# The layer norm's reciprocal root moves to GpSimd as a power, and three softmax and LSTM steps move up

## The chip, the cores and the metric

The kernel runs on one core of a Trainium2 chip. A core has TensorE (PE in the profile, with its weight loads as PEld), VectorE (DVE), ScalarE (ACT), GpSimd (POOL) and SyncE (SP, which here only issues DMAs). The engines run their own instruction streams and wait for each other through semaphores. The metric is the device time of one execution in microseconds (us).

## The reference

The input is x, 32 batches of 256 nodes with 128 features, an adjacency matrix adj (256 x 256) and an edge list of 256 edges (src, dst). Two stages follow each other, each inside a residual layer norm:

```python
h = relu(adj @ (x @ Wg0 + bg0)); h = relu(adj @ (h @ Wg1 + bg1))
for p in 1..4:                      # an LSTM over windows of p nodes; its last state
    h[:, p-1::p] = lstm_last(windows of p nodes of h)          # replaces the window's last node
x1 = layernorm(x + h)               # (v - mean) / sqrt(var + 1e-5)
Xq = x1 @ W_lin.T;  Xv = x1 @ W_val.T          # 4 heads of 32
e = einsum(leaky_relu(Xq[src] + Xq[dst], 0.2), a) + log(adj[src, dst] + 1e-8)
attn = softmax of e over the edges with the same src
out = layernorm(x1 + segment_sum(attn * Xv[dst], src) @ W_out.T)
```

## The kernel before, in words

Nothing sets the order but the program: each engine has one hand-written stream, and each step waits on counting semaphores. The 32 batches go in 16 pairs (NK = 16). Four stages follow each other.

The **first** stage computes the two graph convolutions, pair by pair, into `hT_hi` and `hT_lo` (a value split in two parts for TensorE).

The **LSTM** stage runs 33 steps in the order of the table ORDER; step n is a window length p, a job and a position s. For each step TensorE makes up to four gates (I, G, F, O; eight PSUM banks), ScalarE applies sigmoid or tanh to each (`activate(n, g)`, line 591), VectorE forms the cell (`new_cell`, lines 825 to 834), ScalarE takes its tanh (`tanh_cell`, line 575), and VectorE multiplies it with gate O (`new_state`, line 860), writes the high part back to `hT_hi` or `h_rec_hi` (lines 863 and 866) and then the low part (`low_state`, lines 875 and 878). The first three steps (EARLY = 3) are written out by hand on every engine. Steps 0 to 3 have p = 1; step 4 is the first with p = 2 and reads the state that step 2 wrote.

The **graph** stage runs i = 0, 1, ... with a pipeline of eight depths over the pairs. For pair r: TensorE transposes the states (`rows_of`, line 1198); VectorE adds x (`y`, line 961), takes statistics (line 985) and mean and variance (`mv`, line 998); ScalarE takes the root (`std`, line 664), VectorE its reciprocal (`rstd`, line 966), GpSimd the product of minus mean and rstd for two of the four groups of rows (`shift`, line 482); ScalarE (line 659) and VectorE (line 979) each normalise two groups into `x1`; ScalarE and GpSimd split x1 (`x1_hi` line 648, `x1_lo` line 491); TensorE gathers the rows of the edges' ends (tile `gather`), ScalarE and VectorE split them (`both_hi`, `both_lo`, lines 654 and 990), TensorE makes the queries (tile `lin_hi`) and values, ScalarE copies them (lines 638 and 640), VectorE applies the leaky ReLU (`lr`, line 971) and TensorE makes the scores (tile `head_raw`).

The softmax over edges is done for half of the batches at a time (h = 0, 1), with edges along the free axis: `row_scores` (VectorE, line 917), `turn_scores` (TensorE transposes, line 1253), `maxima` (VectorE scans, lines 924 to 927), `exponentials` (ScalarE, line 631), `exp_sums` (VectorE scans, lines 933 to 936), `reciprocals` and `weights` (VectorE, lines 939 and 942), `turn_weights` (TensorE, line 1260), `attn_of` (VectorE, line 949). Half 0 is threaded into iterations 15 to 19 of the graph stage.

The **rows** stage, r = 0, 1, ..., begins with iteration 19 of the graph stage. For pair r: GpSimd weights the values (`vs`, line 502; pairs 8 to 15 need half 1 of the softmax), TensorE sums over the edges (tile `scatter`, called y below), ScalarE copies (`yt`, line 673), TensorE multiplies with W_out (tiles `lin_raw`, `yt`; called o below), VectorE adds x1 (`z`, line 1015), takes statistics (1029), mean and variance (1042); ScalarE the root (line 690), VectorE its reciprocal (1023) and `shift` (1035), ScalarE normalises (`res`, line 685) and SyncE stores. In row r the engines work on different pairs: TensorE on y of pair r-1 and o of pair r-3, ScalarE on yt of pair r-2, then res of pair r-6, then the root of pair r-4; VectorE on pair r-4. Half 1 of the softmax is threaded into rows 3 to 8 of that stage, ScalarE's exponential at row 5.

ScalarE's functions come in tables, and a change of table is an instruction of its own in the trace (ACT_TABLE_LOAD): Ln, Sqrt, Exp, Sqrt, Exp, Sqrt from the end of the LSTM on.

## Time and profile before

| | us |
|---|---|
| three timed executions | 492.95, 493.63, 492.57; median 492.95 |
| the profiled execution, its own time | 490.76 |
| its span, from the first to the last instruction | 488.9 |

| engine | busy us | share of the span |
|---|---|---|
| TensorE matmul | 454.9 | 93% |
| VectorE | 356.6 | 73% |
| ScalarE | 310.2 | 63% |
| GpSimd | 107.5 | 22% |

The stages by the trace: first to about 89 us, LSTM to 341, graph to 428 and rows to the end at 488.9. The busy share is a mean over stages with different limits, and a busy TensorE can be one that runs at half its clock, so it is read with the granted clock and with what ended each wait.

### The profile page before, as it was taken

To read this page: it belongs to the slowest core of one execution; us is meant where nothing else is said; L and a number is where in the kernel's file an instruction comes from. 1 tells how busy PE (TensorE), PEld (TensorE's weight loads), DVE (VectorE), ACT (ScalarE), POOL (GpSimd) and SP (SyncE) were. 2 spreads that over 40 slices of the span, in tenths; PEclk is the share of its full clock that TensorE was granted. 3 is DMA by queue.
4 is the path that set the end of the run, shared out by engine and by line. 5 is a ranking of instruction groups with operands and counts; after the bars stand their busy time and mean duration, and the time that the engine had idled before them with its cause. 6 is when DMAs were issued, how large, how long until landed. Compare 5 with 4: busy or idle time off the path is not lost.

```text
span 488.9 us, 7313 instructions
## 1 busy us (share of the span) xinstructions
PE 454.9 (93%) x2410; PEld 385.5 (79%) x2410; DVE 356.6 (73%) x730; ACT 310.2 (63%) x464; POOL 107.5 (22%) x135
## 2 busy tenths in 40 slices
PE   5999999979999999999999999996699999897991
PEld 5998987757777877878899777874489898796991
DVE  3777788676687867867687687646797776739885
ACT  4666665757657667555565654445587878545797
POOL 4445473100000000000001222101354333231420
PEclk9999999999999999999999999999599999998897
DMA  5522210000000000000000000000221200001123
GB/s 199 190 66 49 58 46 21 1 0 0 1 0 1 1 0 1 1 1 0 0 1 1 1 0 1 0 1 1 86 73 58 66 22 1 1 1 44 64 108 129
DMA packets 8445, 15.86 MB, mean 32 GB/s; under 512 B 1504, under 2 KB 1888, under 8 KB 8160
## 3 DMA queue, kind: packets, MB, share of 16 engines
q1 hardware_dynamic: 8352, 15.49, 9.6%
q8 instruction: 16, 0.26, 0.2%
q14 instruction: 13, 0.11, 0.1%
q0 software_dynamic: 64, 0.00, 0.0%
HBM read 11.29 MB, written 4.19 MB: 32 GB/s over the span
## 4 chain that ended last, share of the span: by engine, by line
PE 68%; DVE 12%; issue 8%; ACT 6%; POOL 3%; DMA 1%; DVEq 0%; ACTq 0%; POOLq 0%; SPq 0%
PE ps L1060 67%; ACT res L685 1%; PE ps L1198 1%; ACT hT_hi L559 1%; DVE stat L1029 1%; ACT gate L591 1%; DVE x L1015 1%; POOL x_lo L431 1%; DVE h L765 1%; DVE z_lo L759 1%; DVE rden L939 1%; DVE mv L1042 1%; DMA adjT_raw<-in_adjT 1%; DMA out<-res 1%; POOL x_lo L491 1%
## 5 line engine op out<-in xcount | busy, mean ns | idle before, releaser
L591 ACT ACTIVATE gate<-ps,bias_gate 128x1024 f32<-128x1024 f32 (+1 forms) x115 | 119.3, 1087 | 54.7 <-PE ps L1060 53.8
L1060 PE MATMUL ps<-hT_hi,wl_hi 128*128 128x512 f32 (+1 forms) x230 | 73.2, 400 | 3.0 <-DVE hT_hi L866 2.8
L1060 PE MATMUL ps<-hT_hi,wl_lo 128*128 128x512 f32 (+1 forms) x230 | 73.2, 400 | 0.0
L1060 PE MATMUL ps<-hT_lo,wl_hi 128*128 128x512 f32 (+1 forms) x230 | 69.1, 400 | 0.0
L860 DVE TENSOR_TENSOR gate<-gate,tanh_c 128x1024 f32<-128x1024 f32 (+1 forms) x31 | 39.1, 1261 | 40.6 <-ACT tanh_c L575 39.5
L474 POOL TENSOR_TENSOR h_whole<-hT_hi,hT_lo 128x1024 f32<-128x1024 f32 x6 | 15.0, 2508 | 230.1 <-PE ps L1060 230.1
L1060 PEld LDWEIGHTS ps<-hT_hi,wl_hi 128*128 128x128 f32 x230 | 42.8, 190 | 14.6 <-DVE hT_hi L866 3.2
L1060 PEld LDWEIGHTS ps<-hT_lo,wl_hi 128*128 128x128 f32 x230 | 43.6, 191 | 11.2
L1060 PEld LDWEIGHTS ps<-hT_hi,wl_lo 128*128 128x128 f32 x230 | 43.3, 190 | 11.0
L575 ACT ACTIVATE tanh_c<-cell 128x1024 f32<-128x1024 f32 (+1 forms) x24 | 24.6, 1023 | 38.0 <-DVE cell L825 21.0
L1060 PE MATMUL ps<-h_rec_hi,wl_hi 128*128 128x512 f32 (+1 forms) x128 | 38.5, 382 | 0.1
L1060 PE MATMUL ps<-h_rec_hi,wl_lo 128*128 128x512 f32 (+1 forms) x128 | 38.4, 381 | 0.0
L827 DVE TENSOR_TENSOR gate<-gate 128x1024 f32<-128x1024 f32 (+1 forms) x16 | 19.4, 1212 | 22.4 <-ACT gate L591 22.4
L1060 PE MATMUL ps<-h_rec_lo,wl_hi 128*128 128x512 f32 (+1 forms) x128 | 35.6, 380 | 0.0
L1060 PE MATMUL ps<-scatter,vs 128*128 128x256 f32 x128 | 32.6, 400 | 0.0
L1060 PEld LDWEIGHTS ps<-h_rec_hi,wl_hi 128*128 128x128 f32 x128 | 23.7, 188 | 5.3 <-DVE h_rec_hi L863 0.5
L431 POOL TENSOR_TENSOR x_lo<-xs,x_hi 128x512 fp32r<-128x512 f32 x16 | 20.7, 1291 | 32.3 <-ACT x_hi L536 32.2
L1060 PEld LDWEIGHTS ps<-h_rec_hi,wl_lo 128*128 128x128 f32 x128 | 23.8, 188 | 4.5
L1060 PEld LDWEIGHTS ps<-h_rec_lo,wl_hi 128*128 128x128 f32 x128 | 23.7, 188 | 4.4
L1060 PEld LDWEIGHTS ps<-scatter,vs 128*128 128x128 f32 x128 | 24.4, 201 | 3.1
L553 ACT ACTIVATE h<-h 128x512 f32<-128x512 f32 x16 | 10.1, 632 | 25.2 <-DVE h L765 25.2
L502 POOL TENSOR_TENSOR vs<-values,attn 128x512 f32 (+1 forms) x16 | 16.8, 1055 | 38.6 <-PE ps L1060 23.3
(157 smaller groups left out, 976.0 us busy)
## 6 DMA issues: line engine op xcount, KB each, us to landing
xs<-in_x SPq DMA_DIRECT2D x32, 256.0 KB, 2.6
out<-res SPq DMA_DIRECT2D x14, 256.0 KB, 2.0
wl_raw<-in_WihT SPq DMA_DIRECT2D x1, 1024.0 KB, 4.7
wl_raw<-in_WhhT SPq DMA_DIRECT2D x1, 1024.0 KB, 5.5
out<-res_last SPq DMA_DIRECT2D x2, 256.0 KB, 2.0
adjT_raw<-in_adjT SPq DMA_DIRECT2D x1, 256.0 KB, 2.6
layers_raw<-in_layers SPq DMA_DIRECT2D x1, 192.5 KB, 3.8
lin_raw<-in_linear SPq DMA_DIRECT2D x1, 192.0 KB, 2.2
```

Source lines behind the costliest of these rows:

```text
L431: nc.gpsimd.tensor_tensor(x_lo[par][:, :, :, :], xs[par][:, :, :, :], x_hi[par][:, :, :, :].bitcast(F32), ALU.subtract).then_inc(x_split, 1)
L474: nc.gpsimd.tensor_tensor(whole, hi.bitcast(F32), lo.bitcast(F32), ALU.add).then_inc(sum_ready, 1)
L491: nc.gpsimd.tensor_tensor(x1_lo[par][:, :, :], x1[:, bass.ds(i - 2, 1)].rearrange("p k g d -> p (k g) d"), x1_hi[par][:, :, :].bitcast(F32 ...
L502: nc.gpsimd.tensor_tensor(vs[par][:, :, :].rearrange("p g (h d) -> p (g h) d", h=NH), values[:, bass.ds(i, 1)].rearrange("p k g (h d) -> p ...
L553: nc.scalar.activation(h1[par][:, :], h1[par][:, :], ACT.Relu).then_inc(h1_ready, 1)
L559: nc.scalar.activation(hT_hi[:, :, bass.ds((i - 4) * 2, 2)].rearrange("f t b -> f b t"), ps_h2[par].rearrange("f (b t) -> f b t", b=2), AC ...
L575: nc.scalar.activation(flat(tanh_c[par], st), flat(cell_of(st, par), st), ACT.Tanh).then_inc(tanh_ready, 1)
L591: nc.scalar.activation(flat(gate[g][par], st), ps[:, 2 * g:2 * g + len(st["parts"]), 0:st["nw"] * HB], GATE_FUNC[g], bias=bias_gate[:, st[ ...
L685: last = nc.scalar.activation(to[:, g, :], x1[:, at, g, :].rearrange("p k d -> p (k d)"), ACT.Identity, bias=shift[par][:, g:g + 1], scale ...
L827: nc.vector.tensor_tensor(gg, gi, gg, ALU.mult).then_inc(in_gate, 1)
L860: nc.vector.tensor_tensor(go, go, th, ALU.mult).then_inc(h_ready, 1)
L1060: return nc.tensor.matmul(out_, lhsT, rhs, start=start, stop=stop, skip_group_check=True)
```

## The change

GpSimd takes over the reciprocal root of the graph stage: it adds epsilon to the variance and raises the sum to the power -0.5 (a tensor_tensor with a tile of -0.5), ahead of the shift that it already makes. ScalarE's root and VectorE's reciprocal leave that stage; those of the rows stage stay. The tanh of step 2 moves ahead of step 3's gates I and G on ScalarE. On TensorE, at the end of the graph stage, the transposes of the first softmax's weights move behind that iteration's scores, queries and values, and the scores of pair 15 are made with those of pair 14, one iteration earlier; VectorE's copy of the first softmax's weights (`attn_of`) goes from iteration 19 to 20. The second softmax's steps move up by one or two rows on VectorE, TensorE and ScalarE.

```diff
@@ -114,6 +114,7 @@
     eps_ln = sb("all", "eps_ln", [P, 1])
+    minus_half = sb("all", "minus_half", [P, 2 * JT])
     table_load = sb("all", "table_load", [P, 1])
@@ -411,6 +412,7 @@
         nc.gpsimd.memset(ident[:, :], 0.0).then_inc(iotas, 1)
+        nc.gpsimd.memset(minus_half[:, :], -0.5).then_inc(consts, 1)
         nc.gpsimd.iota(iota_i[:, :], pattern=[[1, T]], base=0, channel_multiplier=0).then_inc(iotas, 1)
@@ -450,7 +452,7 @@
         pool.wait_ge(ends_in, 32)
-        pool.wait_ge(consts, 3)
+        pool.wait_ge(consts, 4)
         link(nc.gpsimd.tensor_copy(ends_c[:, :, :], ends_ci[:, :, :]))
@@ -474,14 +476,6 @@
         def graph(i, par):
-            if valid(i - 1):
-
-                pool.wait_ge(rstd_ready, i)
-                ge(pool, x1_scalar, i - 2)
-                for g in range(ACT_GROUPS):
-                    last = nc.gpsimd.tensor_scalar(shift[1 - par][:, g:g + 1], mv[1 - par][:, g, 0:1], rstd[1 - par][:, g:g + 1], -1.0,
-                                                   ALU.mult, ALU.mult)
-                last.then_inc(g_shift, 1)
             if valid(i - 2):
@@ -490,6 +484,19 @@
                                         x1_hi[par][:, :, :].bitcast(F32), ALU.subtract).then_inc(x1_split, 1)
+            if valid(i):
+
+                pool.wait_ge(mv_ready, i + 1)
+                ge(pool, x1_ready, i - 1)
+                ge(pool, x1_scalar, i - 1)
+                nc.gpsimd.tensor_scalar(std[par][:, :], mv[par][:, :, 1], EPS_LN, None, ALU.add).then_inc(std_ready, 1)
+                pool.wait_ge(std_ready, i + 1)
+                nc.gpsimd.tensor_tensor(rstd[par][:, :], std[par][:, :], minus_half[:, :], ALU.pow).then_inc(rstd_ready, 1)
+                pool.wait_ge(rstd_ready, i + 1)
+                for g in range(ACT_GROUPS):
+                    last = nc.gpsimd.tensor_scalar(shift[par][:, g:g + 1], mv[par][:, g, 0:1], rstd[par][:, g:g + 1], -1.0,
+                                                   ALU.mult, ALU.mult)
+                last.then_inc(g_shift, 1)
@@ -608,6 +615,7 @@
         activate(2, GATE_O)
+        tanh_cell(2)
         for n in range(EARLY, NS):
@@ -615,7 +623,7 @@
-                if g == GATE_G and st["s"] == 0:
+                if g == GATE_G and st["s"] == 0 and n > EARLY:
                     tanh_cell(n - 1)
@@ -659,12 +667,9 @@
                 last.then_inc(x1_scalar, 1)
-            if valid(i):
-                act.wait_ge(mv_ready, i + 1)
-                nc.scalar.activation(std[par][:, :], mv[par][:, :, 1], ACT.Sqrt, bias=eps_ln[:, :]).then_inc(std_ready, 1)
         def rows(i, par):
-            if isinstance(i, int) and i == 5:
+            if isinstance(i, int) and i == 4:
                 exponentials(1)
@@ -960,17 +965,13 @@
                                         xs[par][:, :, :, :].rearrange("p b j d -> p (b j d)"), ALU.add).then_inc(y_ready, 1)
-            if valid(i - 1):
-                dve.wait_ge(std_ready, i)
-                ge(dve, x1_scalar, i - 2)
-                nc.vector.reciprocal(rstd[1 - par][:, :], std[1 - par][:, :]).then_inc(rstd_ready, 1)
             if valid(i - 6):
...
                                                in1=qs[par][:, :, :], op0=ALU.mult, op1=ALU.max).then_inc(lr_ready, 1)
-            if i == SHIFT_AT + 3:
+            if i == SHIFT_AT + 4:
                 attn_of(0)
@@ -1006,7 +1007,7 @@
         def rows(i, par):
-            if isinstance(i, int) and i == 8:
+            if isinstance(i, int) and i == 7:
                 attn_of(1)
@@ -1041,7 +1042,7 @@
                 last.then_inc(zmv_ready, 1)
-            for at, part in ((3, row_scores), (4, maxima), (5, exp_sums), (6, reciprocals), (6, weights)):
+            for at, part in ((2, row_scores), (3, maxima), (3, exp_sums), (4, reciprocals), (4, weights)):
                 if isinstance(i, int) and i == at:
@@ -1198,6 +1199,19 @@
+        def scores_of(r):
+
+            pe.wait_ge(lr_ready, r + 1)
+            half = r // (NK // 2)
+            if half:
+
+                pe.wait_ge(y_ready, NK)
+            for b in range(2):
+                for j in range(ET):
+                    c = (r % (NK // 2)) * 2 * NH + b * NH
+                    last = mm(ps_e[half][:, j, c:c + NH], lr[r % 2][:, b, j * P:(j + 1) * P], head_raw[:, :], True, True)
+            last.then_inc(s_ps, 1)
+
         def graph(i, par):
@@ -1216,20 +1230,9 @@
                 turn_scores(0)
-            if i == SHIFT_AT + 3:
-                turn_weights(0)
-            if valid(i - 7):
-
-                pe.wait_ge(lr_ready, i - 6)
-                half = int(isinstance(i, int) and i - 7 >= NK // 2)
-                if half:
-
-                    pe.wait_ge(y_ready, NK)
-                for b in range(2):
-                    for j in range(ET):
-                        last = mm(ps_e[half][:, j, bass.ds((i - 7 - half * (NK // 2)) * (2 * NH) + b * NH, NH)],
-                                  lr[1 - par][:, b, j * P:(j + 1) * P], head_raw[:, :], True, True)
-                last.then_inc(s_ps, 1)
+            for r in {NK + 5: (NK - 2, NK - 1), NK + 6: ()}.get(i, (i - 7,)):
+                if valid(r):
+                    scores_of(r)
             if valid(i - 5):
@@ -1244,6 +1247,8 @@
                 last.then_inc(v_ps, 1)
+            if i == SHIFT_AT + 3:
+                turn_weights(0)
@@ -1267,7 +1272,7 @@
         def rows(i, par):
-            if isinstance(i, int) and i == 4:
+            if isinstance(i, int) and i == 3:
                 turn_scores(1)
@@ -1289,7 +1294,7 @@
                 last.then_inc(o_ps, 1)
-            if isinstance(i, int) and i == 7:
+            if isinstance(i, int) and i == 6:
                 turn_weights(1)
...
         joined(pe, NK, 7, 3, 8, graph, rows)

```

What that does to the order is shown at three places, with rows of the program before and of the changed one (their line numbers differ by the lines that were added).

The first is ScalarE in the LSTM, from gate O of step 2 on: before, gates I and G of step 3 stand ahead of the tanh of step 2's cell (which lies in the tile of gate G, gate_0).

```order
L591 ACTIVATE gate_0<-ps,bias_gate 128x1024 [waits h_split,gate_ps3]
L591 ACTIVATE gate_1<-ps,bias_gate 128x1024 [waits c_ready,gate_ps0]
L591 ACTIVATE gate_1<-ps,bias_gate 128x1024 [waits tanh_ready,c_ready,gate_ps1]
L575 ACTIVATE tanh_c<-gate_0 128x1024 [waits c_ready]
L591 ACTIVATE gate_1<-ps,bias_gate 128x1024 [waits h_split,gate_ps3]
```

After the change, the same five instructions:

```order
L598 ACTIVATE gate_0<-ps,bias_gate 128x1024 [waits h_split,gate_ps3]
L582 ACTIVATE tanh_c<-gate_0 128x1024 [waits c_ready]
L598 ACTIVATE gate_1<-ps,bias_gate 128x1024 [waits c_ready,gate_ps0]
L598 ACTIVATE gate_1<-ps,bias_gate 128x1024 [waits tanh_ready,c_ready,gate_ps1]
L598 ACTIVATE gate_1<-ps,bias_gate 128x1024 [waits h_split,gate_ps3]
```

The tanh has moved ahead of two gates, and both of those now stand behind it.

The second is TensorE in iteration 19 of the graph stage, from the end of pair 13's values on: before, the transposes of the softmax's weights (line 1260) come first.

```order
L1060 MATMUL ps<-lin_raw,dst_x 128x128 x3
L1260 MATMUL ps<-ident,weight 128x64 [waits soft_dve]
L1260 MATMUL ps<-ident,weight 128x64
L1060 MATMUL ps<-head_raw,lr 128x4 [waits y_ready,lr_ready]
L1060 MATMUL ps<-head_raw,lr 128x4 x3
```

After the change, the scores of pair 12 and the queries and values of pair 14 stand ahead of them (line 1265).

```order
L1061 MATMUL ps<-lin_raw,dst_x 128x128 x3
L1061 MATMUL ps<-head_raw,lr 128x4 [waits y_ready,lr_ready]
L1061 MATMUL ps<-head_raw,lr 128x4 x3
L1061 MATMUL ps<-both_hi,lin_hi 128x512 [waits q_ready,both_split]
L1061 MATMUL ps<-both_lo,lin_hi 128x512
L1061 MATMUL ps<-both_hi,lin_lo 128x512
L1061 MATMUL ps<-lin_raw,dst_x 128x128 [waits v_ready,dst_ready]
L1061 MATMUL ps<-lin_raw,dst_x 128x128 x3
L1265 MATMUL ps<-ident,weight 128x64 [waits soft_dve]
L1265 MATMUL ps<-ident,weight 128x64
```

The wait for VectorE's weights has moved behind eleven matmuls that do not need them.

The third is VectorE in the rows stage, from the second half of the last scores on: before, the first pair's residual sum and statistics (lines 1015, 1029, 1042) come ahead of the scans for the maxima, and the second pair's sum ahead of the scans of the exponentials.

```order
L917 TENSOR_SCALAR scores<-ps,log_adj 128x64
L1015 TENSOR_TENSOR x<-ps,x 128x512 [waits o_ps,soft_dve]
L1029 BN_STATS stat<-x 128x6 [waits z_ready]
L1029 BN_STATS stat<-x 128x6 x3
L1042 BN_AGGR mv<-stat 128x2 [waits zstats_ready]
L1042 BN_AGGR mv<-stat 128x2 x3
L924 SCALAR_TENSOR_TENSOR run_f<-pen,ps 64x256 [waits soft_pe]
L925 SCALAR_TENSOR_TENSOR run_b<-pen,ps 64x256 [waits soft_dve]
L926 TENSOR_TENSOR top<-run_f,run_b 64x256 [waits soft_dve]
L927 TENSOR_TENSOR top<-ps,top 64x256 [waits soft_dve]
L1015 TENSOR_TENSOR x<-ps,x 128x512 [waits o_ps,soft_dve]
```

After the change, the eight instructions of the maxima and of the sums come ahead of the first pair's residual sum (line 1016).

```order
L922 TENSOR_SCALAR scores<-ps,log_adj 128x64
L929 SCALAR_TENSOR_TENSOR run_f<-pen,ps 64x256 [waits soft_pe,soft_dve]
L930 SCALAR_TENSOR_TENSOR run_b<-pen,ps 64x256 [waits soft_dve]
L931 TENSOR_TENSOR top<-run_f,run_b 64x256 [waits soft_dve]
L932 TENSOR_TENSOR top<-ps,top 64x256 [waits soft_dve]
L938 SCALAR_TENSOR_TENSOR run_f<-same,ex 64x256 [waits soft_act,soft_dve]
L939 SCALAR_TENSOR_TENSOR run_b<-same,ex 64x256 [waits soft_dve]
L940 TENSOR_TENSOR run_b<-run_b,ex 64x256 [waits soft_dve]
L941 TENSOR_TENSOR den<-run_f,run_b 64x256 [waits soft_dve]
L1016 TENSOR_TENSOR x<-ps,x 128x512 [waits o_ps,soft_dve]
L1030 BN_STATS stat<-x 128x6 [waits z_ready]
```

VectorE now waits for TensorE's transposes and for ScalarE's exponential with the first pair's residual sum queued behind both.

## Rows read from the trace of the kernel before

**Rows 1.** Busy time by stretch: stretch, length, engines, granted clock, DMA share, GB/s.

```profile
107.20:112.00 4.80, 4.78 (x14) 3.75 (x15) 2.30 (x3) 0.67 (x1) 0.00 (x0) 0.64 0.00 0
...
380.00:425.00 45.00, 43.68 (x280) 38.78 (x279) 33.73 (x107) 33.59 (x70) 14.96 (x22) 1.00 0.08 23
...
450.00:454.00 4.00, 3.90 (x10) 3.15 (x11) 3.62 (x18) 1.93 (x6) 0.92 (x1) 0.50 0.17 66
```

**Rows 2.** Timeline near 104 us: start, length, engine, line, operation, [idle before <-releaser].

```profile
100.71 1.22 DVE L825 TENSOR_TENSOR gate<-gate 128x1024 f32<-128x1024 f32 x1
...
104.06 1.05 ACT L575 ACTIVATE tanh_c<-gate 128x1024 f32<-128x1024 f32 x1
...
107.22 0.76 PE L1060 MATMUL ps<-hT_hi,wl_hi 128*128 128x512 f32 x2 [2.77 <-DVE hT_hi L866]
...
108.22 1.29 DVE L878 TENSOR_TENSOR hT_lo<-gate,hT_hi 128x512 fp32r<-128x512 f32 x2
...
111.71 0.65 PE L1060 MATMUL ps<-hT_hi,wl_hi 128*128 128x512 f32 x2
```

**Rows 3.** Timeline at the start of the graph stage.

```profile
344.37 0.38 DVE L998 BATCH_NORM_AGGREGATE mv<-stat 128x2 f32<-128x6 f32 x4
...
345.52 0.66 POOL L482 TENSOR_SCALAR shift<-mv,rstd 128x1 f32<-128x1 f32 x2 [9.14 <-DVE rstd L966]
...
348.79 1.28 POOL L491 TENSOR_TENSOR x_lo<-x,x_hi 128x512 fp32r<-128x512 f32 x1
...
350.12 0.80 PE L1060 MATMUL ps<-gather,x_hi 128*128 128x512 f32 x1 [1.03 <-POOL x_lo L491]
```

**Rows 4.** GpSimd's smallest groups: operation and count | busy us, mean ns | idle before.

```profile
L457 POOL TENSOR_SCALAR key_col<-ends_c 128x2 f32<-128x2 f32 x1 | 0.2, 227 | 0.1
L458 POOL TENSOR_TENSOR key_col<-key_col,iota_col 128x2 f32<-128x2 f32 x1 | 0.2, 199 | 0.1
```

**Rows 5.** Timeline of VectorE in one steady iteration of the graph stage.

```profile
372.88 0.37 DVE L998 BATCH_NORM_AGGREGATE mv<-stat 128x2 f32<-128x6 f32 x4
...
375.29 0.60 DVE L979 TENSOR_SCALAR x<-y,mv,rstd 128x128 f32<-128x128 f32 x2
```

**Rows 6.** Timeline of TensorE at iteration 19: pair 13's values, the weights' transposes.

```profile
420.79 1.05 PE L1060 MATMUL ps<-lin_raw,dst_x 128*128 128x128 f32 x8
422.81 0.34 PE L1260 MATMUL ps<-ident,weight 64*128 64x64 f32 x2 [0.96 <-DVE weight L942]
```

**Rows 7.** Timeline of TensorE in the rows stage: y3, y4, second transposes, y9.

```profile
436.23 1.89 PE L1060 MATMUL ps<-scatter,vs 128*128 128x256 f32 x8
...
438.85 1.89 PE L1060 MATMUL ps<-scatter,vs 128*128 128x256 f32 x8
...
450.10 0.48 PE L1260 MATMUL ps<-ident,weight 64*128 64x64 f32 x2 [2.46 <-DVE weight L942]
...
458.58 1.89 PE L1060 MATMUL ps<-scatter,vs 128*128 128x256 f32 x8
```

**Rows 8.** Timeline of VectorE there: z of pairs 0 to 2, first scan, softmax's reciprocal.

```profile
436.28 0.69 DVE L1015 TENSOR_TENSOR x<-ps,x 128x512 f32<-128x512 f32 x1 [2.32 <-PE ps L1060]
...
438.21 0.65 DVE L924 TENSOR_TENSOR_SCAN run_f<-pen,ps 64x256 f32<-64x256 f32 x1
...
440.50 0.69 DVE L1015 TENSOR_TENSOR x<-ps,x 128x512 f32<-128x512 f32 x1
...
445.68 0.69 DVE L1015 TENSOR_TENSOR x<-ps,x 128x512 f32<-128x512 f32 x1
...
447.88 1.71 DVE L939 RECIPROCAL rden<-den 64x256 f32<-64x256 f32 x1
```

**Rows 9.** Timeline of ScalarE there: a table load, the root, the copy yt.

```profile
441.40 1.28 ACT L690 ACT_TABLE_LOAD   x1
442.82 0.30 ACT L690 ACTIVATE std<-mv,eps_ln 128x4 f32<-128x4 f32 x1
443.03 0.57 ACT L673 COPY yt<-ps 128x512 f32<-128x512 f32 x1
```

## The prediction

> **What bounds the kernel now.** I read the page's busy shares first, then the busy time by stretch with the granted clock, then the chain of waits, and last the timelines of the places where TensorE waits. TensorE is the bound in the long stretches: from 380 to 425 us it is busy for 43.68 of 45.00 us, most of the rest one wait of 0.96 at 422 [rows 1, 6], while VectorE has 33.73 and ScalarE 33.59. Work taken from VectorE or ScalarE there is worth nothing. Time can come only from places where TensorE stands still, and there are four: 2.77 us ahead of LSTM step 4 [rows 2], the start of the graph stage, where the gather waits for x1_lo [rows 3], 0.96 us ahead of the first softmax's transposes [rows 6], and 2.46 us ahead of the second's [rows 7]. Two of them cost more than their length, since the granted clock is low behind them: 0.64 on average from 107.2 to 112, and 0.50 from 450 to 454 [rows 1], the lower of its two levels (1.2 instead of 2.4 GHz).
>
> **The tanh of step 2.** ScalarE runs it at 104.06, although VectorE's product for that cell begins at 100.71 and takes 1.22 [rows 2]. ScalarE has finished gate O of step 2 by then, so with 0.05 for the handoff the tanh can start at 101.98, 2.08 earlier. VectorE then forms the state, and TensorE starts step 4 about 2.05 earlier, at 105.17 instead of 107.22 (0.03 for VectorE's own handoffs). Its idle time shrinks from 2.77 to 0.72 us; the 0.96 us wait at 422 lies in a stretch whose granted clock is 1.00 throughout [rows 1, 6], so I expect no fall here. Step 4's first part took 4.49 us, from 107.22 to 111.71; at 0.64 that is 1.62 us more than at full clock. Against that: gates I and G of step 3 now stand behind the tanh. Gate G was done when the old tanh began (104.06), and is done one activation (1.05) later, at 105.1. VectorE's next product (1.22, like the row at 100.71) ends at 106.3 and the low part (1.29) at 107.6, which is 2.4 us after the new start, where TensorE at full clock wants it after about 1.95 (two thirds of 4.49 x 0.64). So 0.45 of waiting comes back. Sum: 2.05 + 1.62 - 0.45 = **3.2 gained**; 2.05 if the clock falls all the same. Behind it TensorE runs without a gap worth naming, so this is kept.
>
> **The power on GpSimd.** Sixteen additions and sixteen powers on 128x4 are new there; sixteen roots and reciprocals leave ScalarE and VectorE. In the steady iterations all of it is hidden: the variance is done at 372.88 + 0.37 = 373.25 and VectorE normalises at 375.29 [rows 5], 2.04 later. The new path needs 0.04 of handoff, an addition at 0.23 (the 128x2 tensor_scalar [rows 4]), 0.08 to the next instruction, the power p, and 0.04 again: about 0.35 + p. So any p up to 1.7 costs nothing there. At the start of the stage nothing hides it. Variance to shift took 0.77 (344.75 to 345.52 [rows 3]); now it takes 0.43 + p. Two such turns lie ahead of the first x1_lo at 348.79, which releases TensorE at 350.12; VectorE saves one reciprocal in its own queue later on that way (0.17, an estimate from a 128x4 instruction of the size of those in [rows 4]). So the start moves by 2 x (p - 0.34) - 0.17. No row shows a power. From below, p is that of the 128x2 tensor_tensor, 0.20; from above I take a tensor_tensor on 128 times as many elements per row, x1_lo with 1.28 [rows 3, 4]. I take 0.5, near the lower row, since it has the same form and size, and leave 0.3 for the function. That gives **0.1 lost** (0.45 gained to 1.7 lost).
>
> **The table loads.** ScalarE loads six tables from the end of the LSTM on; three are left. Each takes 1.28 us, and behind the one at 441.40 the root starts at 442.82, 0.14 after its end [rows 9]. They lie where ScalarE waits for VectorE, so I cost them at nothing. The Trainium skill (ScalarE: Activation LUTs, What ACT_TABLE_LOAD costs) puts a change of table at about 2.66 us, a load of 1.28 and a drain of 1.38. The load agrees with the row here, the drain does not show. If there were one, the two loads in the rows stage would have held the softmax and the sum would gain up to 2.8 us more.
>
> **The end of the graph stage.** Pair 13's values begin at 420.79 and, at eight matmuls with 0.10 between starts, leave TensorE at 421.6; the transposes start at 422.81 because VectorE's weights are late [rows 6]. Now pair 12's scores and pair 14's queries and values fill that place; what they wait for (leaky ReLU, split and copies) comes from iteration 18, ahead of the weights in VectorE's queue. **1.2 gained.** The weights are used 1.2 us later than they exist, which pair 14's work covers.
>
> **The second softmax.** Before, y3 started at 436.23 and y9 at 458.58, 22.35 us for six rows whose pitch at full clock is 2.62 (436.23 to 438.85) [rows 7]: 15.7 of work, 6.6 of waiting, low clock and transposes. After, y3 starts at 435.03 (the 1.2 above), and the transposes of the scores end one pitch ahead of it, 432.41. From there VectorE works without a break, and y6 is what waits in the end, for yt of pair 4, which stands on ScalarE behind the root of pair 1. The path: scans of the maxima 2.29 (438.21 to 440.50); the exponential, at most the 0.57 of a yt copy, with two handoffs 0.67; the sums 2.98 (440.50 to 445.68 less one row's work of 2.20); the first row's work 1.93 (436.28 to 438.21); reciprocal and weights 2.22 (447.88 to 450.10); the second row's work 2.20 (445.68 to 447.88); root and copy 0.78 (442.82 to 443.60); three handoffs of 0.05 [rows 7 to 9]. That is 13.2, so y6 starts at 445.6, where TensorE was ready at about 443.2. The 2.4 us of waiting come in three pieces (ahead of y5, o3 and y6), none over 1.3, so I let the clock stay up. y9 follows three pitches later at 453.5, and 458.58 - 453.5 = 5.1. **5.1 gained with the 1.2 above.** The weights are done well ahead of their transposes, and the stall that is left is the one on yt. Behind y9 the pitch is 2.62 as before, so this reaches the end.
>
> **Sum.** 3.2 - 0.1 + 5.1 = 8.2 us less. The profiled execution took 490.76 itself (span 488.9), so 482.5 for one like it; the timed median is 492.95, 2.2 above the profiled one, and 492.95 - 8.2 gives **484.7**.
>
> **Rivals.**
>
> *The power is slow (ends slower).* Above p = 1.7 VectorE's normalising waits for it in each of some 13 steady iterations, ahead of the next pair's statistics, and TensorE follows. The loss is 2(p - 0.34) - 0.17 + 13(p - 1.7), which eats the 8.3 of the other parts at p = 2.1. At twice x1_lo, 2.56, it is 15.4, and the time 500. For it: no row has a power, and GpSimd's rows cost 2.5 ns an element, over its fixed 0.2. Against it: only four elements per row. The Trainium skill (GPSIMD Engine Reference, Engine selection) advises against elementwise work there, as VectorE is about twice as fast; no run here shows a power on either. Chance 0.08. A power of about 1.3 would leave 486.4; chance 0.1.
>
> *The clock falls in the rows stage.* The three waits add to 2.4 us within six; before, one of 2.46 was followed by low clock, and from the end of the transposes (about 450.5) y7 and y8 took 8.1 us to y9 at 458.58 instead of two pitches, 5.24: 2.9 lost [rows 7]. That leaves 487.6. For it: the same sum of idle time. Against it: it is spread. Chance 0.2.
>
> *The softmax is repaid.* VectorE does both scans ahead of the first z, so z, the roots and yt are late; if TensorE waits on them as long as it did on the weights, only the 1.2 and the 3.2 stay: 488.6. Chance 0.1.
>
> *The loads were on the path.* Three loads of 1.28 [rows 9] would give 3.85 more: 480.9. Against it: each ended before its input came. Chance 0.02.
>
> *The moves cancel.* A power near 2 or a later yt takes back all: no change; chance 0.05.
>
> **Chances and range.** The forecast has 0.45, between 482.5 and 486 (contention on the sums, the 0.45 wait, p). Two tenths of a per cent, 1 us, is about what a measurement of this kernel can tell. Faster holds the forecast, the clock, the repaid softmax, the middling power and the loads: 0.45 + 0.2 + 0.1 + 0.1 + 0.02 = 0.87; the same 0.05; slower 0.08. The range goes from 482.0 (p at 0.2, no wait of 0.45, sums as short as the maxima, and 1 us less of waiting for yt) to 489.6 (softmax repaid and the start late by 1) and leaves out the slow power and the cancelled moves.
>
> **What would show it.** Right: the tanh at 102, TensorE's idle time ahead of step 4 under 1 us and full clock behind it; a power of about 0.5 us and the first gather about 0.1 later than the earlier LSTM alone gives; no wait ahead of the first transposes of the weights; waits for ScalarE's copies ahead of y5 and y6 in place of the 2.46. Wrong: a power of more than 1.7 us, VectorE waiting for GpSimd in each iteration, or a granted clock of 0.5 between y5 and y8.

## The result, and the profile after

The changed kernel takes **485.93 us** (median of four runs, 485.56 to 486.36) beside 493.29 of the kernel before: ratio 0.985, 95% interval 0.983 to 0.987, 7.4 us less. Forecast were 484.7 and 8.2 less, so time and direction were right. One term of the sum, the price of the power, was not, and the section on why says what kept the time close all the same.

The profiled execution took 485.56, with a span of 483.7 where the one before had 488.9. That is 5.2 us between the traces and 7.4 between the medians, because the kernel before scatters: in 58 later runs it took 489.68 to 494.45, median 492.22. Those with a mean granted clock of 0.970 have a median of 491.8 (37 runs), those at 0.963 493.8 (14), those at 0.976 489.7 (2). The changed kernel, run again beside its relatives (below), gave 486.37 against 492.40, 6.0 less.

First the busy time by stretch, as in [rows 1]: stretch, length, busy time of the engines, granted clock, DMA share, GB/s.

```profile
107.20:112.00 4.80, 4.54 (x20) 3.55 (x20) 0.85 (x2) 3.71 (x4) 0.00 (x0) 1.00 0.00 0
380.00:425.00 45.00, 44.67 (x291) 39.81 (x291) 32.36 (x96) 31.58 (x62) 24.09 (x34) 1.00 0.07 19
450.00:454.00 4.00, 4.00 (x27) 3.69 (x26) 3.70 (x21) 3.76 (x11) 2.09 (x2) 1.00 0.28 109
```

Both stretches that ran at 0.64 and 0.50 are at 1.00 now, and from 380 to 425 TensorE stands still for 0.33 us instead of 1.32. Next the timeline at LSTM step 4, which answers to [rows 2].

```profile
100.59 1.22 DVE L830 TENSOR_TENSOR gate<-gate 128x1024 f32<-128x1024 f32 x1
...
101.84 1.06 ACT L582 ACTIVATE tanh_c<-gate 128x1024 f32<-128x1024 f32 x1 [0.68 <-DVE gate L830]
...
105.01 0.76 PE L1061 MATMUL ps<-hT_hi,wl_hi 128*128 128x512 f32 x2 [0.68 <-DVE hT_hi L871]
...
107.50 1.24 PE L1061 MATMUL ps<-hT_lo,wl_hi 128*128 128x512 f32 x4 [0.26 <-DVE hT_lo L883]
...
108.57 0.65 PE L1061 MATMUL ps<-hT_hi,wl_hi 128*128 128x512 f32 x2
```

The tanh runs 1.25 us behind its product's start instead of 3.35, the idle time ahead of step 4 is 0.68, and a new wait of 0.26 for the low part has come. The idle time is as forecast (0.72), and the new wait is shorter (0.45). The start of the graph stage is not as forecast; it answers to [rows 3].

```profile
341.21 0.38 DVE L999 BATCH_NORM_AGGREGATE mv<-stat 128x2 f32<-128x6 f32 x4
...
341.69 0.25 POOL L492 TENSOR_SCALAR std<-mv 128x4 f32<-128x4 f32 x1 [8.45 <-DVE mv L999]
342.02 1.05 POOL L494 TENSOR_TENSOR rstd<-std,minus_half 128x4 f32<-128x4 f32 x1
...
343.10 0.60 DVE L980 TENSOR_SCALAR x<-y,mv,rstd 128x128 f32<-128x128 f32 x2 [0.93 <-POOL rstd L494]
343.17 0.67 POOL L497 TENSOR_SCALAR shift<-mv,rstd 128x1 f32<-128x1 f32 x2
...
347.14 1.27 POOL L485 TENSOR_TENSOR x_lo<-x,x_hi 128x512 fp32r<-128x512 f32 x1
...
348.46 0.79 PE L1061 MATMUL ps<-gather,x_hi 128*128 128x512 f32 x1 [1.72 <-POOL x_lo L485]
```

From the variance's end (341.21 + 0.38) to the shift are 1.58 us where [rows 3] had 0.77, and the power is 1.05 of it. GpSimd's groups from 340 to 420 us (count | busy us, mean ns | idle before) say that this is its price throughout:

```profile
L494 POOL TENSOR_TENSOR rstd<-std,minus_half 128x4 f32<-128x4 f32 x16 | 16.6, 1036 | 1.3
...
L492 POOL TENSOR_SCALAR std<-mv 128x4 f32<-128x4 f32 x16 | 3.8, 238 | 16.5 <-DVE mv L999 16.4
```

At the end of the graph stage the transposes of the weights follow pair 14's values with no wait, against 0.96 in [rows 6]:

```profile
422.00 1.05 PE L1061 MATMUL ps<-lin_raw,dst_x 128*128 128x128 f32 x8
422.99 0.33 PE L1265 MATMUL ps<-ident,weight 64*128 64x64 f32 x2
```

In the rows stage (TensorE's y3, y5, y6, y9, as in [rows 7]) the 2.46 has become two waits for ScalarE's copy yt. The copy of pair 4 stands behind the root of pair 1. The third wait that was forecast, ahead of o3, did not come. TensorE's rows first:

```profile
433.92 1.89 PE L1061 MATMUL ps<-scatter,vs 128*128 128x256 f32 x8
...
440.45 1.97 PE L1061 MATMUL ps<-scatter,vs 128*128 128x256 f32 x8 [0.99 <-ACT yt L678]
...
445.13 1.97 PE L1061 MATMUL ps<-scatter,vs 128*128 128x256 f32 x8 [1.29 <-ACT yt L678]
...
453.06 1.89 PE L1061 MATMUL ps<-scatter,vs 128*128 128x256 f32 x8
```

ScalarE there, the root of pair 1 and the copy of pair 4:

```profile
444.22 0.30 ACT L695 ACTIVATE std<-mv,eps_ln 128x4 f32<-128x4 f32 x1 [3.91 <-DVE mv L1043]
444.42 0.57 ACT L678 COPY yt<-ps 128x512 f32<-128x512 f32 x1
```

**Cutting the span at landmarks** makes the traces comparable. The stages below run between starts of TensorE's work: A is the LSTM matmul that waits 0.27 for a gate at about 95.5, S step 4, T the first transposes of the graph stage, G its first gather, H the gather of the sixteenth pair, y0 and y9 in the rows stage, then the span's end. What scatters ahead of A (95.19 to 96.68 over the kernels) touches no stage. Each entry is a difference of two starts in one trace, in us; before, for instance, has 95.47, 107.22, 341.60, 350.12, 417.27, 428.15, 458.58 and 488.9.

| kernel | A to S | S to T | T to G | G to H | H to y0 | y0 to y9 | y9 to end |
|---|---|---|---|---|---|---|---|
| before | 11.75 | 234.38 | 8.52 | 67.15 | 10.88 | 30.43 | 30.32 |
| changed | 9.67 | 233.44 | 10.01 | 67.53 | 9.85 | 27.22 | 30.64 |
| tanh alone | 9.67 | 233.45 | 8.51 | 67.45 | 10.88 | 30.61 | 30.73 |
| power alone | 11.74 | 233.26 | 9.61 | 67.53 | 10.89 | 29.16 | 31.43 |
| end alone | 11.75 | 233.18 | 8.10 | 67.61 | 9.84 | 30.31 | 30.39 |
| softmax alone | 11.76 | 234.41 | 8.51 | 67.54 | 10.89 | 27.74 | 30.50 |
| no power | 9.67 | 233.40 | 8.51 | 67.58 | 9.84 | 27.09 | 30.32 |
| two powers | 9.67 | 233.45 | 12.17 | 72.24 | 9.83 | 27.22 | 30.70 |
| yt first | 9.67 | 233.45 | 10.01 | 67.21 | 9.85 | 26.82 | 30.62 |
| yt and z first | 9.67 | 233.44 | 8.51 | 67.58 | 9.84 | 27.37 | 30.49 |
| yt throughout | 9.67 | 233.42 | 8.51 | 67.23 | 9.86 | 25.39 | 32.99 |

Repeated builds of one code agree within 0.1 in most stages (G to H takes 67.2 to 67.6 in every kernel but the one with two powers), so a column of this table tells more than the total.

### The profile page after: what moved, and what is told of

Its sections match the earlier page's. It is cut to its first block and busy times, and to the rows that moved or that the text cites. A ratio compares the mean times of both kernels' runs of the same rounds, so it can differ in the third digit from the quotient of the medians.

```text
span 483.7 us, 7296 instructions
## 1 busy us (share of the span) xinstructions
PE 451.4 (93%) x2410; PEld 381.9 (79%) x2410; DVE 354.4 (73%) x714; ACT 302.0 (62%) x445; POOL 130.3 (27%) x168
## 5 line engine op out<-in xcount | busy, mean ns | idle before, releaser
L1061 PE MATMUL ps<-scatter,vs 128*128 128x256 f32 x128 | 30.5, 381 | 2.3 <-ACT yt L678 2.3
L1061 PEld LDWEIGHTS ps<-scatter,vs 128*128 128x128 f32 x128 | 23.1, 190 | 5.0 <-issue 1.4
```

What stands on the lines that cost most here:

```text
L1061: return nc.tensor.matmul(out_, lhsT, rhs, start=start, stop=stop, skip_group_check=True)
```

## Experiments

**The parts alone.** Four kernels are the kernel before with one part of the change each; times and ratios are beside the kernel before on the same chip (492.09, median of 21 runs).

```diff
 # tanh alone
+        tanh_cell(2)
         for n in range(EARLY, NS):
```

> The kernel before with the tanh of LSTM step 2 moved up alone. Theory (the prediction's term): 3.2 us less than the kernel before, 2.05 from the earlier start of step 4 and the rest from a granted clock of 1.00 behind it; in the profile step 4 starts near 105.0 to 105.2, the idle time ahead of it is under 1 us, and the first gather of the graph stage starts about 3.1 us earlier than 350.12. Rival 1: the clock falls behind the shorter wait too, then 2.05 less. Rival 2: the gain is given back at the start of the graph stage, where the low clock stands, then under 1 us less.

Measured: 489.30, ratio 0.9939 (0.9915 to 0.9962), 2.8 less. A to S is 2.08 shorter and S to T 0.93, with the clock at 1.00 behind step 4; T to y9 is as before. The gain is kept, so rival 2 falls. Rival 1 is not seen in this profile (three of its eight runs, with a mean clock of 0.966 instead of 0.973, took 490.7 to 490.8).

```diff
 # power alone
+                nc.gpsimd.tensor_scalar(std[par][:, :], mv[par][:, :, 1], EPS_LN, None, ALU.add).then_inc(std_ready, 1)
+                nc.gpsimd.tensor_tensor(rstd[par][:, :], std[par][:, :], minus_half[:, :], ALU.pow).then_inc(rstd_ready, 1)
-                nc.scalar.activation(std[par][:, :], mv[par][:, :, 1], ACT.Sqrt, bias=eps_ln[:, :]).then_inc(std_ready, 1)
-                nc.vector.reciprocal(rstd[1 - par][:, :], std[1 - par][:, :]).then_inc(rstd_ready, 1)
```

> The kernel before with the reciprocal root made by GpSimd alone, nothing moved. Theory (after the changed kernel's trace, where one power took 1.04 us): the prediction's formula with that p, 2 x (1.04 - 0.34) - 0.17 = 1.2 us more than the kernel before, all of it at the first gather of the graph stage (near 351.4 to 351.8 instead of 350.12), and nothing in the steady iterations, since 1.04 is under the 1.7 that they hide. Rival 1 (the number forecast, p = 0.5): 0.1 more. Rival 2, the steady iterations pay as well: 1.2 plus 13 times a few tenths, 4 us or more. Rival 3, the three table loads that are gone give time back: no change or less.

Measured: 492.78, ratio 1.002 (1.000 to 1.0039), 0.7 more. By the time alone the theory (1.2) and rival 1 (0.1) can't be told apart. By the stages they can: T to G is 1.09 longer than in the kernel before, and 1.51 longer than in the kernel with the end alone (9.61 against 8.10), which is the fairer pair, since in these two the first two transposes stand 1.47 apart and in the others 1.87 to 1.88. G to H is unchanged. So the place is the theory's and the size near it, and rivals 1, 2 and 3 fall. This profile also shows what the tanh term rested on. Step 4 waits 2.76 as before, and the clock behind it does not fall:

```profile
108.42 0.76 PE L1060 MATMUL ps<-hT_hi,wl_hi 128*128 128x512 f32 x2 [2.76 <-DVE hT_hi L870]
...
111.84 0.65 PE L1060 MATMUL ps<-hT_hi,wl_hi 128*128 128x512 f32 x2
```

Gate O of step 4 starts 3.42 behind step 4 (4.49 in [rows 2]), and S to T is 233.26, not 234.38. In the profiles the fall came in the kernel before and with the softmax alone, not with the power or the end alone, at waits of 2.76 or 2.77 in all four. The LSTM's code is the same in these kernels, so it doesn't decide the fall. That the fall comes in some executions of one kernel and not in others is likely, but with one profile of each kernel it isn't shown.

```diff
 # end alone: turn_weights(0) behind pair 14's queries and values, attn_of(0) one iteration later
+            for r in {NK + 5: (NK - 2, NK - 1), NK + 6: ()}.get(i, (i - 7,)):
```

> The kernel before with the end of the graph stage alone changed (last two scores one behind the other, the first softmax's weights turned behind pair 14's queries and values, its copy one iteration later). Theory: the 0.96 us wait ahead of the transposes of the weights is filled, 1.0 to 1.2 us less. Rival: pair 14's work waits for its own inputs in that place, and nothing is gained.

Measured: 488.91, ratio 0.9933 (0.9913 to 0.9954), 3.2 less. H to y0 is 1.04 shorter, as in the changed kernel; the theory holds. For the other 2.1 the two profiles have two places where no code differs: S to T is 1.2 shorter, since the clock did not fall behind step 4, and T to G 0.4 (the mean clock of its six runs is 0.972 or 0.973, against mostly 0.970). Why the clock did not fall here, no run shows.

```diff
 # softmax alone
-            for at, part in ((3, row_scores), (4, maxima), (5, exp_sums), (6, reciprocals), (6, weights)):
+            for at, part in ((2, row_scores), (3, maxima), (3, exp_sums), (4, reciprocals), (4, weights)):
```

> The kernel before with the second softmax alone moved up, one to two rows earlier. Theory (the prediction's 5.1 without the 1.2 of the graph stage's end): 3.9 us less; the changed kernel's trace shows 3.2 from y3 to y9. Waits ahead of y5, o3 and y6 stand in place of the 2.46 ahead of the transposes, and the granted clock stays at 1.00 there. Rival 1: the clock falls behind those waits, about 1 us less. Rival 2: the median gain of the whole change, 7.4 us, is 2.2 more than the two profiled executions differ by; if those 2.2 lie in the low clock of this stage, this kernel gains 5 to 6.

Measured: 489.21, ratio 0.9947 (0.9924 to 0.997), 2.9 less. y0 to y9 is 2.7 shorter and y9 to the end as before; the clock stays at 1.00 from 444 to 458. TensorE waits 0.99 ahead of y5 and 1.14 ahead of y6, both for yt, and not ahead of o3: the theory's mechanism with one wait fewer, 1.2 short of its size. Both rivals fall.

**The whole beside variants of the power.** Four kernels on one chip, the kernel before at 492.40 (17 runs).

> The changed kernel once more, beside the kernels below on one chip. Theory: its stages add up to what the parts alone showed: 2.08 us earlier start of LSTM step 4, 1.2 more where the kernel before loses clock behind that wait, 1.50 lost at the first gather, 1.04 and 3.1 gained at the two softmaxes, so 5.7 to 6.9 us less than the kernel before, and no fall of the granted clock at step 4 or in the rows stage. Rival: the 7.4 of the first comparison was partly the scatter of the first 16 us, then under 5.5.

Measured: 486.37, ratio 0.9874 (0.985 to 0.9898), 6.0 less, inside the theory's 5.7 to 6.9. The stages are those of the table within 0.1, but for G to H (67.21).

```diff
 # no power: the changed kernel with root and reciprocal as before
-                nc.gpsimd.tensor_tensor(rstd[par][:, :], std[par][:, :], minus_half[:, :], ALU.pow).then_inc(rstd_ready, 1)
+                nc.scalar.activation(std[par][:, :], mv[par][:, :, 1], ACT.Sqrt, bias=eps_ln[:, :]).then_inc(std_ready, 1)
+                nc.vector.reciprocal(rstd[1 - par][:, :], std[1 - par][:, :]).then_inc(rstd_ready, 1)
```

> The changed kernel with the root on ScalarE and the reciprocal on VectorE as before; all moves stay. Theory (the power lies on the path at the start of the graph stage and nowhere else): 1.5 us less than the changed kernel; from the LSTM's last transposes to the first gather 8.1 to 8.5 us instead of 10.0, and 67.5 from the first gather to the sixteenth in both. Rival 1: VectorE and ScalarE, relieved in the steady iterations, give something there, then less than 1 us or more time than the changed kernel. Rival 2: the two table loads of the root that come back hold the softmax or the copies of yt, then no gain.

Measured: 484.23, ratio 0.9837 (0.9813 to 0.9861), 2.1 under the changed kernel. T to G is 8.51, so 1.50 of it lie where the theory has them, and the rest is no stage's; G to H and y0 to y9 are within 0.15 of the changed kernel's. Variance to shift is 0.78 again (343.52 + 0.38 to the second shift below is 0.85):

```profile
341.02 0.38 DVE L999 BATCH_NORM_AGGREGATE mv<-stat 128x2 f32<-128x6 f32 x4
342.18 0.66 POOL L482 TENSOR_SCALAR shift<-mv,rstd 128x1 f32<-128x1 f32 x2 [9.13 <-DVE rstd L967]
...
343.52 0.38 DVE L999 BATCH_NORM_AGGREGATE mv<-stat 128x2 f32<-128x6 f32 x4
344.75 0.67 POOL L482 TENSOR_SCALAR shift<-mv,rstd 128x1 f32<-128x1 f32 x2 [1.91 <-DVE rstd L967]
```

The same kernel again:

> The kernel without the power once more, beside the one above: 484.2, 0.983 to 0.985 of the kernel before, with 8.5 us from the last transposes of the LSTM to the first gather and 27.1 from y0 to y9.

Measured: 483.90, ratio 0.983 (0.9802 to 0.9857), T to G 8.51 and y0 to y9 27.08. This is the version that beats both kernels.

```diff
 # two powers: the changed kernel with the power computed twice, the first result unused
+                nc.gpsimd.tensor_tensor(spare[:, :], std[par][:, :], minus_half[:, :], ALU.pow).then_inc(spare_ready, 1)
+                pool.wait_ge(spare_ready, i + 1)
```

> The changed kernel with the power computed twice in each iteration (the first result isn't used), so that the path from variance to reciprocal root is 1.1 us longer, p in effect 2.15. Theory (the prediction's threshold of p = 1.7 in the steady iterations): 2.2 us more at the first gather, and 13 x (2.15 - 1.7) = 5.9 more up to the sixteenth, so about 8 us more than the changed kernel. Rival (VectorE has idle time that takes the wait up, and TensorE stays the bound): 2.2 more, with 67.5 us from the first gather to the sixteenth as now. Rival 2: nothing, if the power is off the path at the start too.

Measured: 492.61, ratio 1.0006 (0.999 to 1.0021), 6.2 over the changed kernel: 2.16 at T to G as both ways had it, and 4.71 from G to H, not far from the theory's 5.9, but not for its reason. VectorE does wait for GpSimd in each iteration (waits from 360 to 420 us: total, times, longest):

```profile
DVE x L984 <- POOL rstd L498: 17.9, 12, 2.0
```

But in the full iterations TensorE doesn't follow. Its busy time from 375 to 390 is full, and two gathers stand 4.83 apart, where the changed kernel has 4.80 (382.90 and 387.70). First the stretch, then the gathers:

```profile
375.00:390.00 15.00, 15.00 (x97) 13.48 (x96) 10.81 (x41) 10.81 (x23) 13.25 (x19) 1.00 0.19 54
```

```profile
383.99 0.72 PE L1065 MATMUL ps<-gather,x_hi 128*128 128x512 f32 x2
...
388.82 0.72 PE L1065 MATMUL ps<-gather,x_hi 128*128 128x512 f32 x2
```

The 4.71 lie at both ends: the first four distances between gathers are 4.62, 4.62, 4.83, 4.83 against 4.29, 3.11, 3.90, 3.91 of the changed kernel (3.7 more), the last three 4.83, 5.32, 4.58 against 4.36, 4.58, 4.93 (0.9 more), the eight between them 0.2 more in all. At both ends TensorE has only part of an iteration's work, and the pitch that GpSimd's chain imposes with two powers shows (it is busy for 13.25 of 15.00): TensorE's waits for `x1_lo` from 360 to 420 us, three in its third to fifth gather and two in its last three, are below, and the changed kernel has none there. The low clock also lasts longer at the start (0.50 from 354 to 356, where the changed kernel has 1.00).

```profile
PE ps L1065 <- POOL x_lo L487: 3.6, 5, 1.4
```

In the full iterations TensorE's own 4.8 covers GpSimd's chain.

```diff
 # widths: behind GpSimd's graph stage of the changed kernel, results unused
+        for n, cols in enumerate((1, 4, 8, 16)):
+            nc.gpsimd.tensor_tensor(power[:, :cols], wide[:, :cols], wide[:, :cols], ALU.pow).then_inc(wide_done, 1)
+            nc.gpsimd.tensor_tensor(total[:, :cols], wide[:, :cols], wide[:, :cols], ALU.add).then_inc(wide_done, 1)
```

> The changed kernel with powers and additions on 128 rows by 1, 4, 8 and 16 elements behind GpSimd's graph stage, whose results aren't used; only their durations are read. Theory (the price of the power is per element): about 0.4, 1.04, 1.9 and 3.6 us, at 0.21 an element over a start of 0.2, with the additions near 0.2 throughout. Rival (a fixed price of calling the function): about 1.0 at every width.

Measured: 485.52 (one execution). GpSimd's timeline:

```profile
415.68 0.57 POOL L509 TENSOR_TENSOR power<-wide 128x1 f32<-128x1 f32 x1
...
416.60 1.34 POOL L509 TENSOR_TENSOR power<-wide 128x4 f32<-128x4 f32 x1
...
418.29 1.96 POOL L509 TENSOR_TENSOR power<-wide 128x8 f32<-128x8 f32 x1
...
420.61 2.89 POOL L509 TENSOR_TENSOR power<-wide 128x16 f32<-128x16 f32 x1
423.58 0.21 POOL L511 TENSOR_TENSOR total<-wide 128x16 f32<-128x16 f32 x1
```

The price grows with the elements, so the rival falls, but not at one rate: each further element costs 0.26 from 1 to 4, 0.155 from 4 to 8 and 0.116 from 8 to 16, and the theory's 3.6 at 16 is too high. An addition is 0.21 even at 16. The 1.34 here beside 1.04 in the kernel has other operands (2 to the power 2); whether that makes the difference stays open.

**The waits that are left in the rows stage.** Three kernels go after 0.99 and 1.29.

```diff
 # yt first: the changed kernel, yt of pairs 3 and 4 ahead of the roots of pairs 0 and 1
+            if isinstance(i, int) and i in (4, 5):
+                yt_of(i - 1, 1 - par)
```

> The changed kernel with ScalarE's copies yt of pairs 3 and 4 ahead of the roots of pairs 0 and 1 in the rows stage. Theory (y5 and y6 wait for yt only because it stands behind the root on ScalarE): the waits of 0.99 ahead of y5 and 1.29 ahead of y6 go, a wait for the first sum z stays ahead of o3, and y9 comes 1.3 us earlier: 1.3 less than the changed kernel. Rival 1: VectorE's work behind the softmax is the limit, and the time only moves to the wait ahead of o3: under 0.4. Rival 2: a longer single wait there lets the granted clock fall: slower by 1 or more.

Measured: 485.30, ratio 0.9857 (0.9833 to 0.988), 1.1 under the changed kernel beside it; but only 0.41 lie between y0 and y9, the other stages agree, and the two profiled spans differ by 0.2 (484.3 and 484.5): the rest is no stage's. The two waits for yt went, and these two came, for VectorE's z and for a later yt:

```profile
443.47 1.13 PE L1066 MATMUL ps<-lin_raw,yt 128*128 128x128 f32 x8 [1.27 <-DVE x L1021]
...
448.23 1.99 PE L1066 MATMUL ps<-scatter,vs 128*128 128x256 f32 x8 [0.55 <-ACT yt L675]
```

So rival 1 held: z of pair 1 stands behind the softmax's reciprocal on VectorE, and the time moved to the wait for it.

```diff
 # yt and z first: no power; yt of pairs 3 to 5 first, and on VectorE behind z of pair 1:
+            if isinstance(i, int) and i == 5:
+                reciprocals(1)
+                weights(1)
```

> The kernel without the power, with the copies yt of pairs 3, 4 and 5 on ScalarE one iteration earlier and the second softmax's reciprocal and weights on VectorE behind the first sum that the third output product waits for (z of pair 1) instead of ahead of it. Theory (the wait that is left in the rows stage is VectorE's 2.1 us of reciprocal and weights ahead of z of pair 1): no wait above 0.5 us is left there, y9 comes 1.3 to 2 us earlier after y0 than in the kernel without the power (27.1), so 1.3 to 2 us less. Rival: the wait only moves on, to the weights' transposes or to y7: under 0.5.

Measured: 485.14, ratio 0.9847 (0.9818 to 0.9876): 1.2 more than the kernel without the power beside it, not less. y7 came 1.7 earlier behind y0 (20.17 against 21.84), and y8 gave all of it back. It waits for yt of pair 6, which on ScalarE stands behind the result of pair 1 and the root of pair 3, and that root waits for VectorE's variance:

```profile
449.41 0.30 ACT L696 ACTIVATE std<-mv,eps_ln 128x4 f32<-128x4 f32 x1 [1.21 <-DVE mv L1051]
449.65 0.58 ACT L671 COPY yt<-ps 128x512 f32<-128x512 f32 x1
...
450.29 1.99 PE L1069 MATMUL ps<-scatter,vs 128*128 128x256 f32 x8 [1.69 <-ACT yt L671]
```

```diff
 # yt throughout: the same with yt one iteration earlier in all later rows
+            early = not isinstance(i, int) or i > 4
+            if valid(i - 1) and (early or i == 4):
+                yt_of(i - 1, 1 - par)
```

> The kernel of the last ordering experiment with ScalarE's copies of yt one iteration earlier in all later rows as well (yt of pair i-1 ahead of the result of pair i-6 and the root of pair i-4). Theory (the 1.69 us ahead of y8 is yt of pair 6, which stands behind the result of pair 1 on ScalarE): that wait goes, y7 stands 20.2 us after y0 and y9 25.4 instead of 27.1 in the kernel without the power, and the time is 1.3 to 1.7 us under it, near 482.4. Rival: ScalarE, with 2.5 us of work in each pitch of 2.62, or GpSimd's weighted values for y8 become the next wait, and the gain is under 0.5.

Measured: 484.16, ratio 0.9831 (0.98 to 0.9862), the same as without the power. y0 to y9 is 25.39 as expected, 1.7 shorter; y9 to the end is 32.99, 2.7 longer. TensorE now waits at the other end, for z of the last pairs:

```profile
469.58 1.13 PE L1070 MATMUL ps<-lin_raw,yt 128*128 128x128 f32 x8 [1.06 <-DVE x L1022]
...
471.73 1.13 PE L1070 MATMUL ps<-lin_raw,yt 128*128 128x128 f32 x8 [1.03 <-DVE x L1022]
```

VectorE and ScalarE are the bound there: from 458 to 470 they are busy for 10.52 and 11.07 of the 12.00 us, and the chain that ended last holds none of TensorE's work behind 451. What TensorE gains earlier is lost at the end. The power-alone kernel says the same: its clock was low for a shorter time behind the weights' transposes, so y9 came 1.3 earlier behind y0 than before, but its end only 0.2.

## Why the prediction was right, and which step of it was not

The forecast sum was 3.2 - 0.1 + 1.2 + 3.9. By the table, before against changed, it was 3.02 - 1.49 + 1.03 + 3.21; with 0.13 ahead of A, and 0.38 (G to H) and 0.32 (y9 to end) lost, that is the 5.2 between the two spans.

- **The tanh.** Step 4 started 2.08 earlier (2.05 forecast) and ran at full clock. Its first part took 3.56 with the wait of 0.26 for the low part, so 3.30 without (the power-alone kernel's 3.42 with a wait of 0.12 agrees), where the forecast scaled 4.49 by the mean clock to 2.87. So the clock gave 1.19 back, not 1.62, and the wait took 0.26, not 0.45: two errors that partly cancel (0.93 net for 1.17). That the clock might not fall in the kernel before was not in the forecast; against the two profiles where it did not, the term would be 1.8 to 1.9.
- **The power: the step that failed.** "I take 0.5, near the lower row, since it has the same form and size": it takes 1.04, nearer to the rival that gave a power of about 1.3 and 486.4 a chance of 0.1. Its upper bound, 1.28, held. The formula gives 1.23 lost with that p, and 1.50 were measured: variance to shift takes 1.58 and 1.55 in the first two turns (341.59 to 343.17, 344.90 to 346.45) and 0.78 and 0.85 without the power, so the two turns make all of the 1.50, and the 0.17 that the formula takes off for VectorE's reciprocal does not show. The formula has 0.15 at 0.5, so the loss is ten times the forecast.
- **The power in the steady iterations.** That p up to 1.7 is hidden was right for 1.04. The threshold behind it was wrong: at 2.15 the full iterations still cost nothing; 1.7 was VectorE's slack, and TensorE's pitch hides more. The cost comes where the stage fills and drains.
- **The table loads.** Nothing, as forecast: six loads became three, in the kernel without the power four, and between these two no stage but T to G differs by more than 0.4. That sets one load apart; the two that leave the rows stage go with the softmax's move, and no run sets them apart from it. A change of table takes 1.31 in all where its inputs are ready: in the trace before a copy ends at 413.20, and the exponential behind the load starts at 414.51. The Trainium skill (ScalarE: Activation LUTs, What ACT_TABLE_LOAD costs) adds a drain of about 1.38 to the load's 1.28; the load agrees with the rows (1283 ns), and no stage here shows the drain.
- **The end of the graph stage.** 1.02 to 1.05 for 1.2, in every kernel that has it. The place and the work that fills it were right.
- **The second softmax.** The 3.9 was 3.2 to y9 and 2.9 to the end (2.7 and 2.5 with the softmax alone). The path to y6 was right in kind (yt behind the root) and 0.6 short: the first scan starts 2.35 ahead of y3 (431.57), not 2.62, and the second row's work takes 2.48 (441.62 to 444.10), not 2.20. The clock stayed up behind the waits, as taken; by the power-alone kernel, low clock there mostly shifts the time to the end.

In all the sum was 3.0 above what the two spans differ by: 1.4 for the power, 0.7 for the softmax, 0.2 each for tanh and end, 0.6 for places with no term. That the time came within 1.2 all the same is luck: it was counted from the median of the kernel before, 2.2 above its profiled execution, while the changed kernel's profiled execution lies only 0.4 under its median. Why the changed kernel scatters less is not shown. It has lost both waits that low clock followed, but the kernel with the end alone has both and scatters by 1.4 only.

## What to carry to other kernels

An operation that no row shows is priced by what it computes, not by its form: between bounds as far apart as 0.2 and 1.28, take the sum at both and see whether the change still pays without that part (here it pays 1.5 to 2 us more). Whether a longer path is hidden is decided by the pitch of the engine that bounds the loop, and again at the loop's first and last iterations, where that engine has less to do. Cut both traces at the same few instructions before comparing them: scatter ahead of the change, and a clock that fell in one trace and not in the other, then show in a stage of their own.

## What the runs showed of the hardware

- GpSimd's power grows with the elements: 0.57, 1.34, 1.96 and 2.89 us at 1, 4, 8 and 16 a row (1.04 at 4 with the kernel's operands), where its addition costs 0.19 to 0.21.
- After the same idle time of 2.76 or 2.77 us at the same place in four kernels, TensorE's granted clock fell to its lower level in two of the four profiles and stayed at 1.00 in two; the fall cost 1.1 to 1.2 us from step 4 to the LSTM's end.
- VectorE's subtraction and addition in the softmax have the same shape, yet the first takes 0.42 and the second 1.15, with GpSimd's multiplication (436.08, 1.09) running from before the second's start. In the trace before it is the other way round: the subtraction starts at 444.11 under GpSimd's multiplication (443.77, 1.15) and takes 1.09, and the addition behind it 0.42. The Trainium skill (SBUF — State Buffer, SBUF: two separate sides) has VectorE with two SBUF inputs and GpSimd share one port pair under an exclusive lock; these rows agree with it. Those of the changed kernel are:

```profile
435.85 0.42 DVE L940 TENSOR_TENSOR run_b<-run_b,ex 64x256 f32<-64x256 f32 x1
436.30 1.15 DVE L941 TENSOR_TENSOR den<-run_f,run_b 64x256 f32<-64x256 f32 x1
```
